# Attention scores one slot earlier in a software-pipelined stack of recurrences: 79 slots in place of 80, with VectorE's queue reordered

## What was changed

All lags from SCORES on shrink by one, so that the scores of a unit are made in the slot in which the keys of the next pair are projected and moved, and there are 79 slots. On ScalarE the high part of the key operand (`split_xd`) comes before the copies of the attention and of the LSTM's h2. On VectorE the low part (`split_xd`) comes before `products`, and `add_lstm` after `split_att`, at the end of the slot.

```diff
 KEYS = 2
-SCORES = 5
-MIX = 7
-TURN = 8
-FOLD = 8
-OUT = 11
-LSTM_X = 13
-LSTM = 14
-RNN3 = 16
+SCORES = 4
+MIX = 6
+TURN = 7
+FOLD = 7
+OUT = 10
+LSTM_X = 12
+LSTM = 13
+RNN3 = 15
 SLOTS = T + RNN3
...
                 if u is not None:
                     keep_keys(u)
-                u = step_of(slot, TURN)
-                if u is not None:
-                    split_att(u)
-                if t is not None:
-                    keep_h2(t)
                 i = pair_ended(slot)
                 if i is not None:
                     split_xd(i)
+                u = step_of(slot, TURN)
+                if u is not None:
+                    split_att(u)
+                if t is not None:
+                    keep_h2(t)
+                if i is not None:
                     split_q(i)
...
                         normalise(u // 2)
                     weigh(u)
-                if t is not None:
-                    add_lstm(t)
+                i = pair_ended(slot)
+                if i is not None:
+                    split_xd(i)
                 u = step_of(slot, SCORES)
                 if u is not None:
                     products(u)
...
                 u = step_of(slot, TURN)
                 if u is not None:
                     split_att(u)
-                i = pair_ended(slot)
-                if i is not None:
-                    split_xd(i)
+                if t is not None:
+                    add_lstm(t)
```

## What the kernel has to compute

```python
# L0 and L3: RNN      h = tanh(h @ Wh + x_t @ Wx + b)
# L2: LSTM            i, f, o, g = split(x_t @ Wx + b + h @ Wh);  c = sig(f)*c + sig(i)*tanh(g);  h = sig(o)*tanh(c)
# L1: star attention, 16 heads of 64
q = x @ WQ + bq;  k = x @ WK + bk
K = [ak, k[t-1], k[t], k[t+1]]      # ak: key of cond, zeros outside the sequence
V = [av, k[t-1], k[t], k[t+1]]
att = softmax(q . K / 8) @ V;  out = att @ WO + bo
x = x + L0(x);  x = x + L1(x);  x = x + L2(x);  x = x + L3(x)
```

## Baseline

| | |
|---|---|
| time, median of 3 runs | 818.2 us (816.8 to 818.42) |
| profiled execution | 817.38 us |
| its span | 815.6 us |
| granted clock, mean | 0.989 |
| PE busy | 753.0 us (92%) |
| DVE busy | 610.1 us (75%) |
| ACT busy | 338.1 us (41%) |
| POOL busy | 349.4 us (43%) |
| share of PE in the chain that ended last | 75% |
| share of DVE in it | 12% |

### Its profile

How to read it: one execution, slowest core, us unless ns; L and a number is a source line. 1 busy time by engine, 2 the same in 40 slices (tenths; PEclk the granted TensorE clock), 3 DMA queues, 4 the chain that set the end, 5 groups by cost and what they waited for, 6 DMA issues and landing times.

```text
span 815.6 us, 12015 instructions
## 1 busy us (share of the span) xinstructions
PE 753.0 (92%) x4126; PEld 452.3 (55%) x4126; DVE 610.1 (75%) x955; ACT 338.1 (41%) x799; POOL 349.4 (43%) x388
## 2 busy tenths in 40 slices
PE   5798789999999999999999999999999999998986
PEld 2465565656464655556564656556564656554532
DVE  1258888888888887888888878888888877887221
ACT  3443334443444444444434444444444344433232
POOL 0105554454554455444545544554445554355100
PEclk9999999999999999999999999999999999999999
DMA  8612111001111011211111110111110111000000
GB/s 313 240 40 80 37 27 27 22 19 40 39 40 39 22 45 27 53 27 40 29 36 40 39 39 18 49 27 39 27 33 21 39 27 40 13 14 1 14 13 14
DMA packets 21036, 35.65 MB, mean 44 GB/s; under 512 B 3440, under 2 KB 10608, under 8 KB 20336
## 3 DMA queue, kind: packets, MB, share of 16 engines
q1 hardware_dynamic: 20976, 34.88, 15.6%
HBM read 13.89 MB, written 4.19 MB: 22 GB/s over the span
## 4 chain that ended last, share of the span: by engine, by line
PE 75%; DVE 12%; issue 7%; ACT 4%; POOL 1%; DMA 0%; SPq 0%; DVEq 0%; POOLq 0%; ACTq 0%
PE ps_lstm L698 14%; PE ps_lstm L705 10%; PE ps_rnn L668 7%; PE ps_rnn L675 5%; DVE prod L565 5%; PE ps_k L726 4%; PE ps_k L728 3%; PE ps_k L727 3%; PE ps_o L726 3%; PE ps_o L727 3%; PE ps_o L728 3%; PE ps_q L726 3%; PE ps_q L727 3%; PE ps_q L728 3%; PE ps_att L756 3%
## 5 line engine op out<-in xcount | busy, mean ns | idle before, releaser
L275 POOL TENSOR_TENSOR mix<-mix 128x512 f32<-128x512 f32 x64 | 81.6, 1276 | 222.3 <-DVE mix L549 222.3
L705 PE MATMUL ps_lstm<-lstm_wh,h 128*64 128x512 f32 x512 | 133.5, 594 | 0.0
L698 PE MATMUL ps_lstm<-lstm_wx,X 128*64 128x512 f32 x512 | 124.0, 604 | 6.2 <-ACT ps_lstm L342 6.1
L565 DVE TENSOR_TENSOR prod<-ps_q,key 128x1536 f32<-128x1536 f32 (+1 forms) x80 | 112.8, 1426 | 9.0 <-PE ps_q L728 9.0
L545 DVE TENSOR_TENSOR mix<-ps_w,key 128x1536 f32<-128x1536 f32 (+1 forms) x80 | 113.2, 1432 | 1.4 <-DVE ps_w L533 0.2
L572 DVE TENSOR_REDUCE score<-prod 128x24 f32<-128x1536 f32 x64 | 112.2, 1753 | 2.2
L319 ACT ACTIVATE rows<-ps_rnn 128x256 f32<-128x256 f32 (+1 forms) x80 | 30.4, 380 | 198.5 <-PE ps_rnn L675 198.5
L265 POOL TENSOR_TENSOR xd<-X,cond 128x256 f32<-128x256 f32 x32 | 26.2, 819 | 171.8 <-DVE X L517 171.8
L601 DVE TENSOR_TENSOR X<-X,h 128x128 f32<-128x128 f32 x64 | 41.2, 644 | 70.0 <-ACT h L367 70.0
L668 PE MATMUL ps_rnn<-rnn_w,X 128*64 128x256 f32 x512 | 88.1, 395 | 0.5 <-ACT ps_rnn L327 0.5
L280 POOL TENSOR_TENSOR att<-mix 128x512 f32<-128x512 f32 x64 | 82.0, 1282 | 10.8 <-POOL mix L276 10.5
(11 more groups left out here) (94 smaller groups left out, 1393.6 us busy)
## 6 DMA issues: line engine op xcount, KB each, us to landing
key<-key SPq DMA_DIRECT2D x128, 128.0 KB, 2.3
out<-X SPq DMA_DIRECT2D x16, 256.0 KB, 2.5
X<-x_in SPq DMA_DIRECT2D x8, 256.0 KB, 3.1
rnn_w<-rnn_in SPq DMA_DIRECT2D x2, 512.0 KB, 8.6
key<-wk_in SPq DMA_DIRECT2D x1, 1024.0 KB, 8.0
key<-wq_in SPq DMA_DIRECT2D x1, 1024.0 KB, 11.1
mix<-wv_in SPq DMA_DIRECT2D x1, 1024.0 KB, 13.0
X<-wo_in SPq DMA_DIRECT2D x1, 1024.0 KB, 14.9
```

The lines of the kernel that those rows point to most:

```text
L565: last = nc.vector.tensor_tensor(prod[:, j:j + n], ps_q[:].unsqueeze(1).broadcast_to([P, n, HALF]), key[:, h, a:a + n], ALU.mult)
L698: nc.tensor.matmul(ps_lstm[half * N:(half + 1) * N], X[:, k, columns(t)], lstm_wx[:, k, half], start=False, stop=False, skip_group_check=True)
L705: last = nc.tensor.matmul(ps_lstm[half * N:(half + 1) * N], h2[:, k], lstm_wh[:, k, half], start=False, stop=(k == KT - 1), skip_group_che ...
```

## A guess before measuring

TensorE's own work was taken to bound two thirds of the span, 150 to 700 us, and VectorE the fill. 818.2 - 19.5 - 3 = 796, with 1 us for the fill's waits 795 us, range 786 to 805.

## On the chip

The kernel now needs 4.7% less time.

The change takes the kernel from 818.31 to 779.49 us (778.28 to 780.21), ratio 0.9528 with a 95% interval of 0.951 to 0.9545: 38.8 us less, where 23 were forecast. The profiled execution has a span of 777.3 us at a granted clock of 0.995, against 815.6 at 0.989.

A forecast was written before the change was run, and what follows sets the result against it.

The forecast's parts named there:

- Full slots: From 150 to 700 us, TensorE's 12 waits for the low part of the key operand go: minus 19.5 us.
- Fill: Six more TensorE waits there, 8.3 us, count little because VectorE itself sets the pace: 1 us.
- The removed slot: One slot of fill (about 5.5 us) and one of drain (about 8.5) go, one more full slot (10.7) comes: minus 3.
- The new dependence: VectorE's products need keys moved in the same slot; these land at about 409, products are reached at 409.53: just fits.
- The other side: Products wait for moved keys, VectorE's late end holds LSTM and TensorE, about 0.4 us per slot: 822 us; slower 0.04.
- the late addition: At the end of VectorE's slot, the LSTM output's addition falls late but only the next slot needs it; no size given.

## Afterwards

### Why the prediction was wrong

It forecast 795 us (786 to 805) and 779.5 were measured: 38.8 us less where 23 were forecast. The direction was right, and so was the mechanism in the full slots, but a wait was priced too low there (6.8 us of the miss), and in the fill the step was wrong (some 7 us). "Full slots" are those in which all four layers have a step; the fill lies ahead of them, the drain behind. The low part is xd_lo, the rounding remainder of the key operand, which VectorE makes and TensorE's key projection waits for.

**The main cause of the gain is the order of VectorE's queue, not the slot less.** TensorE stood still in every period of four slots because VectorE made the low part of the key operand last in its slot, behind the LSTM output's addition, the products, the reduction and the attention's split. With both reorderings and the lags of before (80 slots) the kernel takes 782.3 us, ratio 0.9535 to the kernel before, against 0.9528 for the whole change. With the split of the key operand alone moved it takes 785.0 us, with the LSTM output's addition alone moved 796.1, beside 819.9 of the kernel before in the same series: the two gains overlap, since each brings the low part forward into the same bubble.

**Full slots: forecast -19.5 us, measured -26.3. This term was mis-sized.** The forecast took TensorE's listed waits for the low part and nothing else. A wait costs more than its idle time. The chain before shows the first matmul behind it at 0.51 us, the timeline at 0.50, where the same matmuls in an unbroken stream advance by 0.23: some 0.27 more each in 12 or 13 waits, about 3.4 us. And behind the waits in two of the periods the granted clock fell. Stretches of the kernel before, with busy times by engine, then granted clock, DMA share and GB/s:

```profile
480.00:484.10 4.10, 2.41 (x12) 1.19 (x9) 3.85 (x8) 2.50 (x6) 2.69 (x4) 0.98 0.00 0
484.10:487.60 3.50, 3.50 (x11) 2.64 (x9) 2.62 (x4) 0.63 (x2) 0.74 (x1) 0.53 0.16 36
487.60:492.50 4.90, 4.90 (x34) 2.37 (x34) 1.94 (x2) 1.24 (x3) 3.91 (x5) 1.00 0.13 28
```

A granted clock of 0.53 is 1.2 GHz for nearly all of the stretch, 2.4 GHz being full speed; TensorE had stood for 1.69 us ahead of the key projection at 483.04. Slot 47, which holds this, took 12.8 us, and so did slot 63, where other periods have 11.2 at that place: 1.6 us each, 3.2 together. Waits of 19.8 (13 over 144 to 680 us), 3.4 and 3.2 make 26.4, beside 26.3 measured. The Trainium skill, "TensorE: Matmul & The Clock Gate", Part 1, says that the clock is throttled by default and that activity of the array releases it; the trace agrees, in that in the full slots it fell only behind idle time of TensorE and came back while TensorE was at work.

**Fill: forecast -1 us for its waits, measured about -8.4. This step failed.** The argument was that in the fill VectorE itself sets the pace, so that 8.3 us of waits of TensorE would give nothing. VectorE was not the pace but half of a loop: it made the low part late, TensorE then projected keys and queries, and VectorE waited for the queries. Both halves stand in the trace before. The chain of the kernel before, around 70 us, and the wait of VectorE from 40 to 150 us:

```profile
69.49 0.90 DVE xd_lo L522
...
70.43 0.50 PE ps_k L726
...
74.81 0.24 PE ps_q L728
...
75.24 1.77 DVE prod L565
```

```profile
DVE prod L565 <- PE ps_q L728: 9.0, 5, 2.8
```

Making the low part earlier breaks the loop. With both reorderings and 80 slots, from 40 to 140 us:

```profile
DVE prod L566 <- PE ps_q L729: 2.1, 1, 2.1
```

The row of 9.0 us was in the page that the forecast was made from. In that kernel the first full slot is reached at 134.3 us in place of 144.0, 9.6 less. Not all of this is the order's. Stretches in the fill of the kernel before, read as those above:

```profile
22.37:28.12 5.75, 5.28 (x17) 2.99 (x17) 2.21 (x2) 1.65 (x5) 0.00 (x0) 0.70 1.05 409
70.43:75.05 4.62, 4.62 (x14) 3.66 (x15) 2.95 (x3) 0.60 (x1) 2.13 (x3) 0.63 0.07 15
87.89:92.89 5.00, 5.00 (x17) 3.83 (x17) 2.85 (x4) 0.60 (x1) 3.25 (x4) 0.66 0.08 18
```

The last two begin behind waits for the low part of 2.3 and 3.6 us, and went with them. The first has nothing to do with the change: it lies ahead of the loop, behind a wait of 2.8 us for ScalarE that the execution with both reorderings has as well, without the half clock. The slot around it takes 5.7 us in the kernel before and 4.2 there, and ScalarE's tanh of slot 3, ahead of every wait for the low part, comes at 27.7 in place of 26.5. So 1.2 of the 9.6 us are chance, and about 8.4 the order's, more exactly that of the low part: with the LSTM output's addition alone moved the first full slot stays at 144.2 us.

**The removed slot: forecast -3 us, not contradicted.** Against the order alone the whole change reaches the first full slot at 131.7 in place of 134.3, and at 130.6 in a second execution. Counted as the forecast did, one slot of fill gives 2.6 or 3.7 us (forecast 5.5), one of drain 11.2 (8.5; 129.9 us for 16 slots, then 118.7 for 15), and one more full slot costs 12.1 (10.7). The spans of the profiled executions are 778.8 with the order alone and 777.3 and 776.0 with the whole change, 1.5 and 2.8 less. The execution with the order alone was the shortest of its four and had no half clock in its fill (granted clock 1.00 over it, 0.97 and 0.99 in the two others). By the ratios to the kernel before (0.9535 with the order alone, 0.9528 and 0.9519 with the whole change) the slot gives 0.6 and 1.3 us, and there the intervals overlap. So its size stays open between nothing and some 3 us.

**The new dependence fits, but only in this order.** The forecast said that the keys moved in the same slot land just in time, with about 0.5 us to spare. It counted from the first of the two key transfers; the second is issued 0.5 us later, so nothing was to spare. After the change VectorE waits ahead of its products in 24 places of the full slots, 19.0 us in all and up to 2.2. TensorE loses nothing by it: its view of waits over the full slots is empty. The path was judged rightly, but on a slack that was not there, so its coming out harmless was in part luck. And the forecast counted the slot's 3 us without asking what the shorter lag does by itself. Alone, with the queues in the old order, it makes the kernel slower, 855.8 us, ratio 1.043: the low part then falls into the second of two slots without output projection, the waits grow to 2.9 us each, and behind 11 of the 12 in the full slots TensorE runs at half clock for about 3.5 us (granted clock 0.79 or 0.80 over the 8 us behind the wait). The other side that the forecast named, VectorE ending late and holding the LSTM, exists as well: with the whole change but the addition put back ahead of the products the kernel takes 799.8 us against 778.9. There the addition and the low part behind it ran beside GpSimd's additions and took 1.36 and 1.49 us where the shortest take 0.28 and 0.41, and VectorE's attention split came late for TensorE (8.2 us of waits in 12). The forecast called the late addition harmless; it is more than that, it is what makes the short lag affordable.

**Sum.** 815.6 - 26.3 (full slots) - 8.4 (fill, order) - 3.9 (the rest of the fill's 12.3: the slot less, and what differs from one execution to the next) + 0.2 (last 16 slots) = 777.2, beside a span of 777.3. Since the stretches were cut from the same two executions, their sum has to agree; only the prices within the full slots are a check.

Open: no run has the addition ahead of the products without GpSimd beside it, so how the 21 us divide is read from the trace alone. In the slot that loses time its wait for h2 is 0.13 us and the stretched instructions cost 2.2. Longer waits for h2, up to 1.6 us, stand in slots that take no longer than after the whole change.

### To carry to other kernels

When an operation that feeds the bottleneck engine stands last in another engine's in-order queue, first move it to where its inputs are ready, and count the bubble at more than its idle time: the restart of the first matmul and a possible stretch at half clock come with it. When an engine looks like the pace-setter of a stretch, look whether it waits in turn for the engine that it holds up; if both rows stand in the trace, they form a loop and the gain is that of the loop. Shortening a pipeline's lag by one moves work between slots of different length, so test it only with the queue order that it needs.

### What the runs showed of the hardware that was not expected

A VectorE addition of two SBUF operands stretches beside GpSimd. The 128x128 addition of the LSTM output took from 0.274 us to 1.407 us in the kernel before (median 0.454), and in the kernel with it back ahead of the products it took 1.36 beside a GpSimd addition of 1.27, and the low part behind it 1.49 beside one of 1.31, where it takes 0.41 when it comes just before them. The products, which read one operand from PSUM, kept 1.76 us in the same company (beside a GpSimd addition of 1.39 in the kernel after); the median in the kernel before is 1.75. The Trainium skill, "GPSIMD Engine Reference", Specifications, says that GpSimd's SBUF interfaces are shared with VectorE, with contention when a VectorE instruction has two SBUF inputs; the traces agree.

The clock of TensorE fell to 1.2 GHz behind a wait of only 1.69 or 1.70 us in two periods of the kernel before and not in the other ten, among them three with a wait of 1.69 (granted clock 1.00 over the 8 us behind those at 303.85, 393.45 and 574.18). With the lags alone the waits were 2.3 to 3.4 us and it fell behind 11 of 12; behind one of 2.8 us it stayed at 1.00. In the fill the same wait of 2.8 us was followed by half clock in one execution and not in another. So the same idle time does not bring the same clock, and each such stretch can put up to about 1.6 us into a comparison of two single executions.
